# Ten constants loaded behind the stores of split weights instead of between the tiles of x

**Profiler page.** How to read it: one execution, slowest core, us unless ns; L and a number is a source line. 1 busy time by engine, 2 the same in 40 slices (tenths; PEclk the granted TensorE clock), 3 DMA queues, 4 the chain that set the end, 5 groups by cost and what they waited for, 6 DMA issues and landing times.

```text
span 2130.4 us, 30660 instructions
## 1 busy us (share of the span) xinstructions
PE 2021.2 (95%) x10528; PEld 1525.8 (72%) x10528; DVE 1961.2 (92%) x2376; ACT 1478.5 (69%) x2193; POOL 1811.5 (85%) x776
## 2 busy tenths in 40 slices
PE   7999999999999799999999997999999999899998
PEld 6877778877565577788876555878875557686686
DVE  4459999999999999999999999999999999999944
ACT  4478877787576777777886657677796666957632
POOL 3459998989998999889899998988799998889950
PEclk9999999999999899999999999999999999999999
DMA  8787866654333347755464333585463437454440
GB/s 277 280 283 262 277 201 201 199 176 132 91 102 109 126 155 243 256 174 194 163 198 112 109 98 103 162 281 184 147 202 112 116 92 239 151 167 128 135 145 40
DMA packets 168762, 363.21 MB, mean 170 GB/s; under 512 B 18656, under 2 KB 45408, under 8 KB 168608
## 3 DMA queue, kind: packets, MB, share of 16 engines
q1 hardware_dynamic: 168608, 361.26, 52.6%
HBM read 292.35 MB, written 68.85 MB: 170 GB/s over the span
## 4 chain that ended last, share of the span: by engine, by line
DVE 37%; PE 29%; issue 12%; ACT 4%; POOL 3%; SPq 1%; DMA 1%; DVEq 0%; POOLq 0%; ACTq 0%
DVE drive L1347 21%; PE bank L1221 9%; DVE y_acc L1372 9%; PE state_t L1166 7%; PE bank L1198 3%; PE bank L1200 3%; PE bank L1199 3%; DVE channels L1379 3%; POOL drive L1816 2%; DVE channels L1416 1%; SPq L1132 1%; ACT decay L1604 1%; PE bank L1166 1%; DVE rows L1426 1%; POOL y_acc L1821 1%
## 5 line engine op out<-in xcount | busy, mean ns | idle before, releaser
L1816 POOL TENSOR_TENSOR drive<-delta_u,b_bcast 128x2048 f32<-128x2048 f32 x255 | 1169.3, 4587 | 69.8 <-PE state_t L1166 63.9
L1347 DVE TENSOR_TENSOR_SCAN drive<-decay,drive 128x512 f32<-128x512 f32 x1024 | 1191.7, 1202 | 7.1 <-POOL drive L1816 3.3
L1604 ACT ACTIVATE decay<-delta,a_sb 128x512 f32<-128x512 f32 x1024 | 693.4, 688 | 350.0 <-DVE drive L1347 344.1
L1166 PEld LDWEIGHTS state_t<-identity,drive 128*128 128x128 f32 x4096 | 478.5, 142 | 258.1 <-DVE drive L1347 79.6
L1166 PE MATMUL state_t<-identity,drive 128*128 128x128 f32 x4096 | 574.4, 277 | 57.0 <-DVE drive L1347 34.8
L1198 PE MATMUL bank<-cols_high,w_split 128*128 128x512 f32 (+1 forms) x1248 | 528.2, 423 | 29.2 <-DVE cols_low L1491 13.7
L1372 DVE SCALAR_TENSOR_TENSOR y_acc<-state_t,c_rows,y_acc 128x512 f32<-128x512 f32 x699 | 493.5, 731 | 16.3 <-PE state_t L1166 14.8
L1200 PE MATMUL bank<-cols_high,w_split 128*128 128x512 f32 (+1 forms) x1248 | 493.5, 395 | 0.0
L1199 PE MATMUL bank<-cols_low,w_split 128*128 128x512 f32 (+1 forms) x1248 | 490.9, 393 | 0.0
L1221 PE MATMUL bank<-channels,w_raw 128*128 128x512 f32 x896 | 423.9, 594 | 1.7 <-ACT delta L1709 1.5
L1821 POOL TENSOR_TENSOR y_acc<-y_acc,scaled 128x512 f32<-128x512 f32 x261 | 336.6, 1290 | 80.2 <-ACT scaled L1624 79.8
(11 more groups left out here) (215 smaller groups left out, 1425.0 us busy)
## 6 DMA issues: line engine op xcount, KB each, us to landing
w_split<-w_split SPq DMA_DIRECT2D x304, 512.0 KB, 4.3
b_bcast<-b_rows SPq DMA_DIRECT2D x256, 256.0 KB, 3.4
w_raw<-in_w_out SPq DMA_DIRECT2D x112, 256.0 KB, 3.0
w_raw<-in_w_in SPq DMA_DIRECT2D x64, 256.0 KB, 4.3
gates<-scratch SPq DMA_DIRECT2D x64, 256.0 KB, 3.7
scratch<-gates SPq DMA_DIRECT2D x64, 256.0 KB, 4.6
rows<-in_x_rows SPq DMA_DIRECT2D x4, 2048.0 KB, 10.5
out<-rows SPq DMA_DIRECT2D x16, 512.0 KB, 4.4
```

The lines of the kernel that those rows point to most:

```text
L1166: last = engine.transpose(bank[0:tile.shape[1], i * P:(i + 1) * P], tile, identity[:, :])
L1347: engine.tensor_tensor_scan(state, decay[(GT * s + t) % DECAYS][:, :], state, 0.0, ALU.mult, ALU.add).then_inc(signal["scan"])
L1604: engine.activation(decay[i % DECAYS][:, :], delta[:, g % 2, t, :], ACT.Exp, scale=a_sb[:, j, n:n + 1]).then_inc(signal["decay"])
L1816: engine.tensor_tensor(drive[key % DRIVES][:, :, :], du[:, :, :], row, ALU.mult).then_inc(signal["drive"])
```

**Timings so far.**

| | before |
|---|---|
| median of the timed runs | 2135.93 us |
| the profiled execution, its own time | 2132.45 us |
| its span in the trace | 2130.4 us |
| TensorE (PE) busy | 2021.2 us, 95% |
| VectorE (DVE) busy | 1961.2 us, 92% |
| GpSimd (POOL) busy | 1811.5 us, 85% |
| ScalarE (ACT) busy | 1478.5 us, 69% |
| DMA, mean over the span | 170 GB/s |
| DMA, share and rate from 0 to 10 us | 0.58, 177 GB/s |
| DMA, share and rate from 10 to 20 us | 0.87, 300 GB/s |

**Reference program.**

```python
proj = x @ W_in.T                                  # W_in: 4096 x 1024
u, gate = split(proj, 2)
u = silu(causal_conv(u, conv_w, K=4) + conv_b)     # 2048 channels
dt, Bm, Cm = split(u @ Wx.T, [64, 80])
dt, Bm, Cm = rmsnorm(dt, dt_ln_w), rmsnorm(Bm, b_ln_w), rmsnorm(Cm, c_ln_w)
delta = softplus(dt @ Wdt.T + dt_bias)
state = exp(delta_t * A) * state + (delta_t * u_t) * B_t    # 512 steps, 2048 x 16 states
y = (state @ C_t + u * D_param) * silu(gate)
x = layernorm(x + y @ W_out.T)
# feed-forward: x @ W.T + b, plus the low-rank product (A, B) of the rank that softmax(x @ gate_w.T + gate_b) picks
x = layernorm(x + ffn(x))
```

**Patch.** SyncE's item between x1 and x2 now loads only conv_w and conv_b, on a semaphore of their own. The 512 KB of lora_b are loaded behind the fourth store of split weights, on a second new semaphore, and the other nine one by one behind the fifth to the thirteenth store. The readers wait for the semaphore of their group; the squares and statistics of the product with Wx wait for all nine.

```diff
-        consts = [(conv_w[:, :, :], ins["conv_w"]), (conv_b[:, :], ins["conv_b"]), (a_sb[:, :, :], ins["A"]),
-                  (dt_bias[:, :], ins["dt_bias"]), (d_param[:, :], ins["D_param"]),
+        conv_consts = [(conv_w[:, :, :], ins["conv_w"]), (conv_b[:, :], ins["conv_b"])]
+        lora_const = drive[0][:, 0:H // T, :].rearrange("p a t -> p (a t)"), ins["lora_b"]
+        consts = [(a_sb[:, :, :], ins["A"]), (dt_bias[:, :], ins["dt_bias"]), (d_param[:, :], ins["D_param"]),
                   (dt_ln_w[0:R, :], ins["dt_ln_w"]), (dt_ln_w[R:P, :], ins["dt_ln_w"]),
                   (b_ln_w[:, :], ins["b_ln_w"]), (c_ln_w[:, :], ins["c_ln_w"].partition_broadcast(P)),
-                  (ffn_b[:, :], ins["ffn_b"]), (gate_b[:, :], ins["gate_b"].partition_broadcast(P)),
-                  (drive[0][:, 0:H // T, :].rearrange("p a t -> p (a t)"), ins["lora_b"])]
-        CONSTS = 16 * len(consts)
+                  (ffn_b[:, :], ins["ffn_b"]), (gate_b[:, :], ins["gate_b"].partition_broadcast(P))]
+        CONV_CONSTS, CONSTS = 16 * len(conv_consts), 16 * len(consts)
...
                 if stage == "consts":
-                    load_consts()
+                    load_conv_consts()
...
                     engine.dma_start(split_dram[key[0]][:, 0:planes, 0:WK * cols],
                                      pair[:, 0:planes, 0:WK * cols].bitcast(F32)).then_inc(store_sem(key), 16)
+                    nth = count["w_store", key]
+                    if nth == 4:
+                        engine.dma_start(*lora_const).then_inc(lora_loaded, 16)
+                    elif nth > 4 and nth - 5 < len(consts):
+                        engine.dma_start(*consts[nth - 5]).then_inc(const_loaded, 16)
...
                 elif stage == "ssm_stat":
+                    e.wait_ge(const_loaded, CONSTS)
...
                 elif stage == "u_tap":
...
-                    e.wait_ge(const_loaded, CONSTS)
+                    e.wait_ge(conv_loaded, CONV_CONSTS)
...
                 elif stage == "ssm_square":
...
+                    e.wait_ge(const_loaded, CONSTS)
...
                 elif stage == "lora_high":
-                    e.wait_ge(const_loaded, CONSTS)
+                    e.wait_ge(lora_loaded, 16)
```

More of the change, by code:

```diff
@@ L925, in build_mixer_ffn @@
         rows_loaded, b_stored, const_loaded = sem("rows_loaded"), sem("b_stored"), sem("const_loaded")
+        conv_loaded, lora_loaded = sem("conv_loaded"), sem("lora_loaded")
         identity_zeroed, identity_made = sem("identity_zeroed"), sem("identity_made")
@@ L1041, in _, with load_conv_consts @@
             e = Once(engine)
-            def load_consts():
-                for dst, src in consts:
-                    engine.dma_start(dst, src).then_inc(const_loaded, 16)
+            def load_conv_consts():
+                for dst, src in conv_consts:
+                    engine.dma_start(dst, src).then_inc(conv_loaded, 16)
             for _, stage, key in plan.work["SP"]:
                 if stage == "consts":
-                    load_consts()
+                    load_conv_consts()
                 elif stage == "x_load":
```

**Effect.** The edit hardly moved the run time (-0.27%).

In 21 runs beside as many of the kernel before, the changed kernel took 2131.48 us in the median (2129.62 to 2133.62) against 2137.59 us (2133.86 to 2141.17). The ratio, which is taken over all the runs and not from the two medians, is 0.9973 with a 95% interval from 0.9967 to 0.9979: 5.8 us less, (1 - 0.9973) x 2137.6, with an interval from 4.5 to 7.1 us. The medians themselves lie 6.1 us apart.

What follows compares the result with a forecast made beforehand. Prediction: TensorE is held up by x's tiles, and they by SyncE's queue. Idle of 3.82 us plus 1.3 us of slow clock make 5.1: 2135.9 - 5.1 = 2130.8, with a little lost 2131.0 us, range 2128.5 to 2135.0.

Steps and rivals of the forecast that it cites:

- The ten issues take 5.18 us, and TensorE's idle of 3.8 us goes: SyncE's queue before x2: moving ten issues, 5.18 us, brings x2's low part near 11.4 us, removing TensorE's 3.82 us idle.
- Eight slow matmuls instead of fourteen, 1.3 us: TensorE's clock at the start: without the gap only eight matmuls are slow, saving 6 x 0.215 = 1.3 us.
- TensorE is through with the first two tiles, then waits for the next: TensorE at the start: through with x0 and x1 at 12.76 us, it idles until 16.58, 3.82 us, for x2.
- It reaches the end, no later wait takes it back: From 20 us on: TensorE paces the front, VectorE's middle is nearly full in unchanged order, so the 5.1 us gain stays.
- The moved loads may cost a few tenths, or starve TensorE several times: Shared DMA engines, 20 to 40 us: a few tenths lost; rival, split weights delayed in first 60 us, 2139 us; slower 0.06.

**Why the prediction was right.**

**The main cause.** SyncE issues every load, and ten issues of constants stood between two tiles of x, from 4.50 to 9.68 us. Without them the third tile of x was issued at 4.49 us and split at 9.21 instead of 15.18 us, TensorE's 3.8 us of idle before its seventh matmul disappeared, and all that follows moved ahead: GpSimd's first product for the scan began at 142.0 and, in a second execution, 140.6 us, against 145.9 and 145.8 us before. The time fell from 2137.59 to 2131.48 us, ratio 0.9973 [0.9967, 0.9979].

The forecast was 2131.0 us, 4.9 us less than 2135.93, the median of three runs that it started from. That the measured median lies within 0.5 us of it is partly luck: the kernel before turned out 1.7 us slower over 21 runs, and the gain was larger than forecast, 5.8 us (4.5 to 7.1) by the ratio and 6.1 us by the medians; the two differences nearly cancel. The gain itself, 4.9 us, lies inside the measured interval.

What shows that this is the cause and not something beside it: with all ten constants in one go just ahead of the tile of x that is loaded last the kernel took 0.9993 [0.9984, 1.0002] of the time before, and TensorE idled 2.31 us at the first matmul that reads that tile; with the same ten loads one place later, behind the last tile, it took 0.9972 [0.9962, 0.9981] and TensorE didn't idle. The stores, behind which the change puts the constants, play no measurable part.

**"The ten issues take 5.18 us, and TensorE's idle of 3.8 us goes": right.** With the nine small constants moved and the 512 KB of lora_b left in place, the kernel took 0.9976 [0.9968, 0.9985]; with lora_b alone moved 0.9994 [0.9985, 1.0003]. It is the number of issues, 0.47 to 0.62 us each and 5.18 us for the ten, that mattered, more than the bytes: from one start to the next SyncE took 0.47 us for the 512 KB of lora_b and 0.48 us for the 8 KB of dt_bias. Busy tenths of the DMA engines and GB/s in 40 slices of 0 to 30 us say the same, first of the kernel before, then of the changed one:

```profile
DMA  0059997899501085299999999999999999896369
GB/s 0 0 104 347 331 238 243 311 379 297 101 3 10 6 55 50 28 388 377 410 412 393 399 388 418 415 391 418 415 437 415 382 442 388 303 440 279 36 161 382
```

```profile
DMA  0049897999999999999999999999899599955995
GB/s 0 0 71 369 306 208 262 330 268 334 349 374 284 276 352 374 358 407 412 404 423 401 445 407 399 434 421 399 287 429 396 189 123 317 423 196 172 397 308 97
```

A slice is 0.75 us. Before, the engines moved 3 to 101 GB/s from 7.5 to 12.7 us, where the changed kernel has 276 to 374. The Trainium skill, page "DMA: Bandwidth & Descriptors", section "Bandwidth", says that transfers under 64 KB are dominated by their descriptors and not by their bytes. The trace agrees so far that bytes did not decide: from issue to landing, a constant of 0.1 KB (b_ln_w) took 2.4 us, one of 2 KB (gate_b) 4.4 us and one of 8 KB (D_param) 3.1 us. What held the tiles of x back here was SyncE's time for the issues.

A late issue makes the gap without any constant, too: with the third tile held back to 8.82 us by a wait and nothing in its place, TensorE idled 1.67 us in three waits, and the first product for the scan was only 2.5 us ahead of the kernel before.

**"Eight slow matmuls instead of fourteen, 1.3 us": a step that held in one execution and failed in another.** The changed kernel ran fourteen matmuls at the slow spacing, 0.43 us instead of 0.23, in the first trace, as many as before, and eight in the second, with the same start and no idle in either. Their 15th matmuls began at 15.91 and 14.78 us, 1.1 us apart. The forecast took the number of slow matmuls for a consequence of the gap alone. The other runs bear that out in part: of six executions in which TensorE did not idle before the spacing fell, four had eight slow matmuls, one eleven and one fourteen; in three with a gap of 2.6 to 3.8 us it was thirteen, fourteen and nineteen, and in one with a gap of 0.3 us eight. So a closed gap made eight the usual number and did not settle it. The term is one of 0 to 1.1 us, not a sure 1.3. The Trainium skill, page "TensorE: Matmul & The Clock Gate", Part 1, says that the count of slow matmuls varies between runs of one kernel, and names 6, 11 and 14. The trace agrees: 8 and 14 in two executions of the changed kernel.

**"TensorE is through with the first two tiles, then waits for the next": the reading was wrong, the number right.** The first six matmuls read one tile, the first, with two weights; the second tile loaded is used much later. The seventh matmul does need the third tile, so the idle belongs where it was put. Nor did only two tiles and two small constants lie ahead of it in SyncE's order: four loads of weights came first, in both kernels alike. The tile loaded last is needed sooner than its place suggests, by the 19th matmul. In the changed kernel it was in time: its low part was there at 14.49 us, and that matmul began at 16.84 us.

**"It reaches the end, no later wait takes it back": right in the timed runs, not to be seen in one pair of traces.** TensorE passed the lead on. These rows are its 15th matmul and a run of 32 products of 96 columns that comes some 95 us later, in the kernel before, in the changed one and in the changed one's second execution:

```profile
20.06 0.43 PE L1200 MATMUL bank<-cols_high,w_split 128*128 128x512 f32 x1
...
116.36 3.78 PE L1253 MATMUL state_t<-w_raw,channels 128*128 128x96 f32 x32 [0.71 <-ACT channels L1661]
```

```profile
15.91 0.39 PE L1206 MATMUL bank<-cols_high,w_split 128*128 128x512 f32 x1
...
112.15 3.78 PE L1259 MATMUL state_t<-w_raw,channels 128*128 128x96 f32 x32 [0.71 <-ACT channels L1668]
```

```profile
14.78 0.40 PE L1206 MATMUL bank<-cols_high,w_split 128*128 128x512 f32 x1
...
111.01 3.78 PE L1259 MATMUL state_t<-w_raw,channels 128*128 128x96 f32 x32 [0.71 <-ACT channels L1668]
```

The changed kernel is ahead by 4.15 us at the first mark, 4.2 at the second and 3.9 at the first product for the scan; in its second execution by 5.3, 5.35 and 5.3 us. Behind that the traces are too unsteady to follow it. From the first product for the scan to the end of the span two executions of the kernel before took 1984.5 and 1989.9 us, two of the changed kernel 1989.4 and 1987.5. Waits of 1 to 2 us come and go in both. One of them stands at TensorE near 2045 us in the timelines, where the wait for y_rest is 0.22 us in one execution of the kernel before, 1.94 us in its other one, and 1.92 us in the changed one:

```profile
2045.37 0.47 PE L1283 MATMUL bank<-w_split,y_high 128*128 128x512 f32 x1 [0.22 <-DVE y_rest L1445]
```

```profile
2049.72 0.47 PE L1283 MATMUL bank<-w_split,y_high 128*128 128x512 f32 x1 [1.94 <-DVE y_rest L1445]
```

```profile
2045.45 0.47 PE L1289 MATMUL bank<-w_split,y_high 128*128 128x512 f32 x1 [1.92 <-DVE y_rest L1451]
```

The gain in time, 5.8 us (4.5 to 7.1), agrees within its interval with the lead at the start, 3.9 and 5.3 us and 4.6 in the mean, though the lower one alone lies outside it. Whether a further part of about a microsecond comes from elsewhere stays open; the second timing of the changed kernel, 0.9977 [0.9967, 0.9988], 4.9 us, asks for none.

**"The moved loads may cost a few tenths, or starve TensorE several times": neither was seen.** In the changed kernel TensorE was busy 20.00 of 20.00 us from 20 to 40 us and again from 40 to 60 us, and its lead near 112 us was as large as at its 15th matmul.

**What to carry to other kernels.**

Where one engine issues all loads, each small constant ahead of a critical tile costs its issue, about half a microsecond, however few its bytes; put them all behind the last tile that something waits for, and look up which tile that is by its use, since one place too early left a gain of only 1.5 us, not clear of none (0.9993 [0.9984, 1.0002]). A shift at the start of this kernel, whose order is fixed, was kept to the end within what the timed runs resolve, but single traces of 2 ms vary by 5 us behind it: measure it at a point near the start and in many timed runs, not by two spans.

**What was not expected of the hardware.**

- With the same start and no idle, the spacing of TensorE's matmuls fell from 0.43 to 0.23 us after 8 of them (at 13.4 us) in one execution and after 14 (at 15.9 us) in another of the same kernel, worth 1.1 us at TensorE's 15th matmul.
- The column of the granted clock has 1.00 at these first slow matmuls, and 0.50 at matmuls of the same spacing behind a gap of 3.8 us.
- The third 256 KB tile of x was split 3.4 us after its issue with the nine small constants right ahead of it, 3.1 us after it with no constant there, and 5.5 and 5.2 us after it with the 512 KB of lora_b ahead as well.
- The stretch from the first product for the scan to the end took 1984.5 to 1992.4 us over ten executions of kernels that don't differ there, part of it in steps of about 1.1 us at one and the same place.
